# Exponentials by head and bank, first queries picked by TensorE, gates, keys and the last scatter moved: a fused two-layer kernel on one core

**Profiler page.** One profiled execution on the slowest core, in us unless ns is written; L12 is line 12 of the kernel. 1 busy time (PEld: TensorE's weight loads), 2 busy tenths in 40 slices (PEclk: granted clock), 3 DMA queues, 4 the chain that ended last, 5 costly groups with the idle time before them and its releaser, 6 DMA issues.

```text
span 473.1 us, 6970 instructions
## 1 busy us (share of the span) xinstructions
PE 372.5 (79%) x2596; PEld 311.5 (66%) x2596; DVE 285.3 (60%) x554; ACT 233.2 (49%) x408; POOL 143.4 (30%) x140
## 2 busy tenths in 40 slices
PE   0747673699999999999983377758897788999996
PEld 0525562699889898898982245436564446788985
DVE  3997874257558595664621645736765325678871
ACT  1755411457666666765544341325647641555651
POOL 2043315220536547214056000000002102556664
PEclk9886557689999999999996587959999969999998
DMA  8970601304573846689995359993101010000000
GB/s 254 389 278 3 211 0 48 119 24 147 140 244 57 243 150 159 203 262 116 131 234 98 94 103 182 130 121 26 52 5 51 7 42 1 0 12 22 15 24 22
DMA packets 52843, 52.28 MB, mean 111 GB/s; under 512 B 20564, under 2 KB 45446, under 8 KB 52808
## 3 DMA queue, kind: packets, MB, share of 16 engines
q1 hardware_dynamic: 49096, 47.10, 39.4%
q0 software_dynamic: 3712, 4.72, 5.7%
HBM read 40.43 MB, written 11.25 MB: 109 GB/s over the span
## 4 chain that ended last, share of the span: by engine, by line
PE 48%; DVE 19%; DMA 13%; ACT 6%; issue 6%; POOL 4%; SPq 2%; POOLq 0%; DVEq 0%; ACTq 0%
DMA residual_rows<-W,SM 4%; PE PS L1722 4%; PE PS L1724 4%; PE PS L1723 4%; PE PS L1930 3%; PE PS L1898 3%; PE PS L1864 3%; DMA q_packed<-max_rows 3%; PE PS L1741 2%; PE PS L1884 2%; ACT W L1034 2%; PE PS L1743 2%; PE PS L1742 2%; PE PS L1848 2%; DMA W<-in_ctx_dram 2%
## 5 line engine op out<-in xcount | busy, mean ns | idle before, releaser
L1722 PE MATMUL PS<-xT_high,w_high 128*128 128x288 f32 x224 | 67.8, 303 | 4.8 <-DVE SCR L1327 3.3
L1724 PE MATMUL PS<-xT_high,w_low 128*128 128x288 f32 x224 | 67.7, 302 | 0.0
L1723 PE MATMUL PS<-xT_low,w_high 128*128 128x288 f32 x224 | 67.5, 301 | 0.0
L711 POOL DMA_INDIRECT residual_rows<-W,SM x24 | 39.4, 1640 | 83.3 <-ACT W L933 61.4
L1327 DVE TENSOR_TENSOR SCR<-SCR,PS 128x288 f32<-128x288 f32 x56 | 25.3, 452 | 55.4 <-PE PS L1724 47.3
L1228 DVE TENSOR_TENSOR w_low<-W,w_high 128x896 fp32r<-128x896 f32 x48 | 55.3, 1160 | 0.0
L1449 DVE TENSOR_REDUCE SM<-PS 128x4 f32<-128x1024 f32 x32 | 38.5, 1220 | 27.6 <-PE PS L1864 27.6
L1722 PEld LDWEIGHTS PS<-xT_high,w_high 128*128 128x128 f32 x224 | 43.7, 195 | 5.2 <-DVE SCR L1327 3.5
L1034 ACT ACTIVATE W<-PS 128x1024 f32<-128x1024 f32 x32 | 32.8, 1024 | 28.8 <-PE PS L1884 28.7
L860 ACT ACTIVATE w_high<-W 128x896 fp32r<-128x896 f32 x48 | 45.0, 946 | 0.0
L913 ACT ACTIVATE SCR<-PS 128x288 f32<-128x288 f32 x56 | 23.1, 412 | 42.1 <-PE PS L1724 41.6
(11 more groups left out here) (274 smaller groups left out, 850.3 us busy)
## 6 DMA issues: line engine op xcount, KB each, us to landing
W<-in_L_ffn_w_dram SPq DMA_DIRECT2D x24, 896.0 KB, 8.3
k_packed<-key_parts SPq DMA_DIRECT2D x6, 512.0 KB
q_packed<-query_parts SPq DMA_DIRECT2D x12, 128.0 KB, 4.7
q_packed<-query_parts SPq DMA_DIRECT2D x6, 256.0 KB, 9.1
SCR<-inverses SPq DMA_DIRECT2D x12, 128.0 KB, 2.9
X<-in_x_dram SPq DMA_DIRECT2D x2, 512.0 KB, 4.2
W<-in_ctx_dram SPq DMA_DIRECT2D x1, 1024.0 KB, 9.0
residual_rows<-X SPq DMA_DIRECT2D x1, 1024.0 KB, 4.5
```

Of the source, the lines that this page charges most:

```text
L711: nc.gpsimd.indirect_dma_start(ACC_d[:, :], bass.IndirectOffsetOnAxis(ap=sc_i[0:n, col:col + 1], axis=0), ys[e % 2][0:n, c, :], None, comp ...
L1722: nc.tensor.matmul(dst, hi[:, block], xT_hi[e % 2][:, k, :], start=(k == 0), stop=False)
L1723: nc.tensor.matmul(dst, hi[:, block], xT_lo[e % 2][:, k, :], start=False, stop=False)
L1724: last = nc.tensor.matmul(dst, lo[:, block], xT_hi[e % 2][:, k, :], start=False, stop=(k == KD - 1))
```

**Old kernel.**

| | before |
|---|---|
| median of 3 runs | 471.84 us (470.02 to 472.25) |
| profiled execution, its own time | 474.87 us |
| its span in the profile | 473.1 us |
| mean granted TensorE clock | 0.884 |
| PE (TensorE matmul) busy | 372.5 us, 79% |
| PEld (weight load) busy | 311.5 us, 66% |
| DVE (VectorE) busy | 285.3 us, 60% |
| ACT (ScalarE) busy | 233.2 us, 49% |
| POOL (GpSimd) busy | 143.4 us, 30% |
| last expert's products end, queries, attention, maps | near 248, 264 to 286, 286 to 390, 390 to the end |

**Computes.**

```python
x = x + tanh(g_xattn[0]) * _L0_xattn_ref(_layernorm(x), ctx_2048)          # quantised product with the context
x = x + tanh(g_ffn[0]) * _L0_ffn_ref(_layernorm(x), gate_w, w1, w2, w3)    # 8 experts, top 2, M = 896
x = x + tanh(g_xattn[1]) * _L1_xattn_ref(_layernorm(x), ctx_2048, mask, norm_w, wq, wk, wv, wo, wg)
x = x + tanh(g_ffn[1]) * _L1_ffn_ref(_layernorm(x), A, B, W, bias)         # 64 maps of rank 16, top 4

def _L1_xattn_ref(hidden_states, memory_tokens, memory_mask, norm_w, wq, wk, wv, wo, wg):
    B, L, C = hidden_states.shape          # 4, 256, 256; NH = 16 heads of HD = 16
    x = rmsnorm(hidden_states, norm_w)
    q = (x @ wq.T).reshape(B, L, NH, HD)
    k = (memory_tokens @ wk.T).reshape(B, M, NH, HD)
    v = (memory_tokens @ wv.T).reshape(B, M, NH, HD)
    attn = jnp.einsum('blhd,bmhd->bhlm', q, k) * scale
    attn = jnp.where(memory_mask[:, None, None, :], attn, -jnp.inf)
    attn = jax.nn.softmax(attn, axis=-1)
    out = jnp.einsum('bhlm,bmhd->blhd', attn, v).reshape(B, L, C) @ wo.T
    gate = jax.nn.sigmoid(x @ wg.T)
    return gate * out
```

**Change tried.**

- `exps` takes two exponentials for a pair, one for each bank (each head), and `scores_T` fills and signals the two banks apart, with the plain scores of a later pair between them. `pv` and `out_product` are cut in pieces.
- `score_groups` goes from 3 to 1 for sequence 0, and from 2 or 3 and 2 or 1 to 2 for the next two; `AHEAD` goes from 4 to 5.
- For the first sequence the packed queries come from TensorE: a matrix `pick` of zeros and ones moves the rows, and ScalarE and VectorE copy the result into `Qp`. The second and third part of the queries still go through memory; the third is packed after the transfer of the first maxima. VectorE splits these two parts between the maxima of the first round.
- The 8 gate products are behind the first round of plain scores: 3 behind its last pair, 5 among the scores of sequence 1.
- The key halves are stored after the load of expert 4, and three of the six packing transfers stand between the loads of experts 5, 6 and 7.
- GpSimd's `prepare` (zero fills, widened wo) stands ahead of the scatter of expert 6 instead of expert 7, and the widening of the first values behind the last scatter. The transposes of wo stand before those of the queries.

```diff
-AHEAD = 4
+AHEAD = 5
...
 def pair_ahead(b, hp):
 
-    return (b + 1, AHEAD + hp) if hp < NP - AHEAD else (b + 2, hp - AHEAD)
+    return (b + 1, AHEAD + hp) if hp < NP - AHEAD else (b + 2, hp - (NP - AHEAD))
 
 
 def pair_banks(b, hp):
 
-    return (4 if b else 2) * (hp % 2)
+    return 4 * (hp % 2) if b else 2 * (1 - hp % 2)
...
-MAP_STEPS = {(B - 2, 5): 4, (B - 2, 6): 5, (B - 2, 7): 6, (B - 1, 1): 7, (B - 1, 2): 8}
-
-
-def score_groups(b, hp):
-
-    return (3, 2 + hp % 2, 2 - hp % 2)[b]
+MAP_STEPS = {(B - 2, 5): 4, (B - 2, 6): 5, (B - 2, 7): 6, (B - 1, 4): 7, (B - 1, 5): 8}
+OUT_STEPS = {(2, 0): (0,), (2, 1): (1,), (2, 2): (2, 3), (3, 1): (0,), (3, 2): (1, 2), (3, 3): (3,)}
+
+
+def score_groups(b):
+
+    return (1, 2, 2)[b]
...
+            def store_keys():
+
+                sp.wait_ge(s_kpart, KD)
+                for j in range(2):
+                    sp.dma_start(KP_d[j].rearrange("(c p) t -> p c t", p=P), k_halves[j]).then_inc(s_kpst, 16)
+
+            def pack_keys(n, i):
+
+                sp.wait_ge(s_kpst, 32)
+                sp.wait_ge(s_kvst, 48)
+                sp.dma_start(rows_of(Kp, i, n * HD, (n + 1) * HD), KP_d[K_PART[n]].rearrange("(h i d) t -> i d h t", i=2, d=HD)[i]).then_inc(s_kp, 16)
+
             for e in range(RAW, E_N):
                 sp.wait_ge(s_dn, JF * (e - RAW + 1))
                 load_expert(e)
-
-            sp.wait_ge(s_kpart, KD)
-            for j in range(2):
-                sp.dma_start(KP_d[j].rearrange("(c p) t -> p c t", p=P), k_halves[j]).then_inc(s_kpst, 16)
-            sp.wait_ge(s_kpst, 32)
-            sp.wait_ge(s_kvst, 48)
-            for n, j in enumerate(K_PART):
-                for i in range(2):
-                    sp.dma_start(rows_of(Kp, i, n * HD, (n + 1) * HD), KP_d[j].rearrange("(h i d) t -> i d h t", i=2, d=HD)[i]).then_inc(s_kp, 16)
+                if e == E_N - 4:
+                    store_keys()
+                if e == E_N - 3:
+                    pack_keys(0, 0)
+                    pack_keys(0, 1)
+                if e == E_N - 2:
+                    pack_keys(1, 0)
+            pack_keys(1, 1)
+            for i in range(2):
+                pack_keys(2, i)
...
+            store_queries(1, CHUNKS[1])
+            pack_queries(1, CHUNKS[1])
+            store_queries(2, CHUNKS[2])
+
             def max_rows(b):
 
                 sp.wait_ge(s_nmc, b + 1)
@@ -576,6 +602,7 @@
                         sp.dma_start(rows_of(Qp, i, ROWS_S + j, ROWS_S + j + 1)[:, :, bass.ds(b * S, S)], mT[i * NP:(i + 1) * NP, j, :].bitcast(F32)).then_inc(s_nmd, 16)
 
             max_rows(0)
+            pack_queries(2, CHUNKS[2])
...
-                pool.wait_ge(s_vr, 16)
-                widen_values(0)
...
-                if e == E_N - 1:
+                if e == E_N - 2:
                     prepare()
                 add(e)
                 if e + 4 < E_N:
                     fetch(e + 4)
-                if 1 <= e <= KD:
-                    key_parts(e - 1)
+                if e < KD:
+                    key_parts(e)
...
+            pool.wait_ge(s_vr, 16)
+            widen_values(0)
...
+            def first_queries(n, half):
+
+                act.wait_ge(s_fqp, n + 1)
+                rows = slice(half * ROW_HALF, half * ROW_HALF + ROWS_QK)
+                nc.scalar.activation(Qp[rows, 2 * n:2 * n + 2, 0:S], psum[4 + n % 2][rows, :].rearrange("p (h t) -> p h t", h=2), ACT.Copy).then_inc(s_fq0, 1)
+
+            copy_x3T(0)
+            root(6, OTHERS)
+            root_rms(7, OTHERS)
+            for c in range(KD):
+                query_high(0, c)
+            copy_x3T(1)
+            first_queries(0, 0)
+            first_queries(1, 0)
+            copy_x3T(2)
+            for c in range(KD):
+                query_high(1, c)
+            for n in (2, 3):
+                first_queries(n, 0)
+                first_queries(n, 1)
+            for c in range(KD):
+                query_high(2, c)
...
-                    act.wait_ge(s_ST, g + 1)
-                    if hp % 2 == 0 and (not isinstance(b, int) or g >= 4):
+                    if hp % 2 == 0 and g >= 4:
                         act.wait_ge(s_PV, b * 4 + hp // 2 - 1)
-                    nc.scalar.activation(probs[hp % 4].rearrange("p g m l -> p (g m l)"), PS[:, 2 * BANK:4 * BANK], ACT.Exp).then_inc(s_pt, 1)
-                    if hp == 0 and b:
+                    for i in range(2):
+                        act.wait_ge(s_ST, 2 * g + i + 1)
+                        nc.scalar.activation(probs[hp % 4][:, i, :, :].rearrange("p m l -> p (m l)"), psum[2 + i], ACT.Exp).then_inc(s_pt, 1)
+                    if hp == 1 and b:
                         copy_chunk(b - 1, 3, 1 - u)
-                    if hp % 2 == 0 and hp:
+                    if hp % 2 and hp > 1:
                         copy_chunk(b, hp // 2 - 1, u)
                     if (b, hp) in MAP_STEPS:
...
+            v.wait_ge(s_dn, JF * (E_N - 1))
+            nc.vector.memset(pick.bitcast(F32), 0.0).then_inc(s_pick, 1)
+            v.wait_ge(s_pick, 1)
+            nc.vector.tensor_copy(pick[:, :, 6 * HD:8 * HD].rearrange("p h (r d) -> p h r d", d=HD),
+                                  ident[:, :].rearrange("p (h d) -> p h d", d=HD).unsqueeze(2).to_broadcast([P, P // HD, 2, HD])).then_inc(s_pick, 1)
...
+            def first_queries_high_rows(n):
+
+                v.wait_ge(s_fqp, n + 1)
+                nc.vector.tensor_copy(Qp[ROW_HALF:ROW_HALF + ROWS_QK, 2 * n:2 * n + 2, 0:S],
+                                      psum[4 + n % 2][ROW_HALF:ROW_HALF + ROWS_QK, :].rearrange("p (h t) -> p h t", h=2)).then_inc(s_fq1, 1)
+
+            normalise(x3n, CHUNKS[1]).then_inc(s_x3n, 1)
+            for c in range(KD):
+                query_low(0, c)
+            normalise(x3n, CHUNKS[2]).then_inc(s_x3n, 1)
+            for n in range(2):
+                first_queries_high_rows(n)
...
             for hp in range(NP):
                 max_pair(0, hp)
+                if hp < KD:
+                    query_low(1, hp)
+                if KD < hp <= 2 * KD:
+                    query_low(2, hp - KD - 1)
             max_parts(0)
             max_copy(0)
...
+            def first_queries(n):
+
+                if n >= 2:
+                    pe.wait_ge(s_fq0, n - 1)
+                    pe.wait_ge(s_fq1, n - 1)
+                for hp in (2 * n, 2 * n + 1):
+                    c = hp // NC
+                    for k in range(4):
+                        h, at = (2 * hp + k // 2) % (P // HD), (6 - 2 * k) * HD
+                        last = nc.tensor.matmul(psum[4 + n % 2][:, (hp % 2) * S:(hp % 2 + 1) * S], pick[:, h, at:at + P],
+                                                q_parts[:, k % 2, c * B * S:c * B * S + S], start=(k == 0), stop=(k == 3))
+                last.then_inc(s_fqp, 1)
...
-            def scores_T(b, hp):
+            def scores_T(b, hp, i):
 
                 g = b * 8 + hp
                 if g:
-                    pe.wait_ge(s_pt, g)
+                    pe.wait_ge(s_pt, 2 * g - 1 + i)
+                rows = slice(i * ROW_HALF, i * ROW_HALF + ROWS_ST)
                 for m in range(TB):
-                    for i in range(2):
-                        rows = slice(i * ROW_HALF, i * ROW_HALF + ROWS_ST)
-                        last = nc.tensor.matmul(psum[2 + i][:, m * S:(m + 1) * S], Kp[rows, hp, b * S + m * P:b * S + (m + 1) * P],
-                                                Qp[rows, hp, b * S:(b + 1) * S], start=True, stop=True)
+                    last = nc.tensor.matmul(psum[2 + i][:, m * S:(m + 1) * S], Kp[rows, hp, b * S + m * P:b * S + (m + 1) * P],
+                                            Qp[rows, hp, b * S:(b + 1) * S], start=True, stop=True)
                 last.then_inc(s_ST, 1)
 
-            def pv(b, c):
-
-                pe.wait_ge(s_pt, b * 8 + 2 * c + 2)
-                if c == 0:
-                    pe.wait_ge(s_vw, b + 1)
-                if not isinstance(b, int) or b * 4 + c >= 1:
-                    pe.wait_ge(s_A, b * 4 + c)
-                for m in range(TB):
-                    for i in range(HC):
-                        r = 32 * i
-                        last = nc.tensor.matmul(psum[6][r:r + 32, 0:S], v_wide[:, m, c * HC + i, :],
-                                                probs[(2 * c + i // 2) % 4][:, i % 2, m, :], start=(m == 0), stop=(m == TB - 1))
-                last.then_inc(s_PV, 1)
+            def pv(b, c, m):
+
+                if m == 0:
+                    pe.wait_ge(s_pt, 2 * (b * 8 + 2 * c + 2))
+                    if c == 0:
+                        pe.wait_ge(s_vw, b + 1)
+                    if b * 4 + c >= 1:
+                        pe.wait_ge(s_A, b * 4 + c)
+                for i in range(HC):
+                    r = 32 * i
+                    last = nc.tensor.matmul(psum[6][r:r + 32, 0:S], v_wide[:, m, c * HC + i, :],
```

(132 more changed lines are left out.)

74 lines of the change are left out of this document (38 added, 36 removed).

**Effect.** The edit saved 2.9% of the run time.

| | before | after |
|---|---|---|
| median | 472.04 us (470.02 to 473.20, 4 runs) | 459.06 us (457.76 to 461.39, 4 runs) |
| ratio | | 0.9712, 95% interval 0.9667 to 0.9756 |
| profiled execution, its span | 474.87 us, 473.1 us | 461.39 us, 459.5 us |
| mean granted TensorE clock | 0.884 | 0.892 |
| PE busy | 372.5 us, 79% | 377.3 us, 82% |

The change made the kernel 13.0 us faster, 2.9%. Each experiment ran beside the kernel before on the same chip; in some, one or two of four executions ran some per cent slower at a lower clock, the ratios leave those out, and one kernel is left with two executions and no ratio.

A forecast was written before the change was run, and what follows sets the result against it. Where the change acts, round trips rather than one engine were taken to bound the kernel. Terms: 14 (earlier attention) + 2.5 (scatter) + 5 (halves) + 1 (borders) - 4 (given back) = 18.5 us gained, giving 453 us, range 445 to 464.

The forecast's parts named there:

- The round trip of the first queries: Before the attention: TensorE picks the rows instead of a trip through memory; first scores near 277, about 9 us earlier.
- The first maxima: Before the attention: maxima no longer share their transfer with the last packing; 3 to 4 us allowed instead of 8.18.
- The last scatter: Among the experts: moving GpSimd's preparation from before it is worth up to 4 us, 2.5 counted.
- The halved exponentials and the borders: In the attention: halves overlap with scores, 0.15 us a pair, 5 us in all; 1 us at the sequence borders.
- What is given back in sequence 0: Third part of the queries packed later and wanted earlier: 3 us of waiting lost in sequence 0.
- The end: After the attention: about 1 us lost, as the square root moves behind the last exponential.
- The prediction's slower case: Attention: one plain score for three lowers the clock; 30 us lost against 18.5 gained, 483 us; slower given 0.03.

**Why the prediction was right in direction and range, and where its sum went wrong.**

The forecast was 453 us (445 to 464), measured were 459.06 us; it counted 18.5 us of gain and 13.0 came.

**Main cause of the outcome.** The kernel is faster because the attention begins 18.6 us earlier (first exponential at 295.37 us instead of 313.92), through serial waits that were taken away, and not all of it arrives, because the third part of the queries, now packed behind the first maxima, stretches sequence 0 from 16.9 to 24.5 us. Both halves of this are measured: with the first queries sent through memory again the kernel lost 7.1 us, and with the third part's packing left out it took 448.21 us, 13.0 less than the changed kernel, and sequence 0 took 14.9 us.

**Where the sum went wrong.** The prediction had the attention start 16.5 us earlier, be 3 us shorter, and 1 us given back behind it: 18.5. In the two traces the start is 18.6 us earlier, the attention from its first to its last exponential is 6.8 us longer (74.8 against 68.0), and the part behind it is 1.8 us shorter: 13.6, of which the medians show 13.0. So the start was 2.1 us better than forecast, the end 2.8 us better, and the attention 9.8 us worse; the range held the result because the three errors partly cancel.

**The round trip of the first queries: right.** The prediction put the first scores 9 us earlier by picking. From the statistics of x to the first plain scores it was 21.9 us before and 12.2 after, 9.7 less. With the round trip put back TensorE waited 10.84 us again.

**The first maxima: right.** It allowed 3 to 4 us of transfer in place of 8.18. From their issue to the first exponential it was 11.15 us and is 7.4, 3.8 us less. The round of maxima in between took 17.6 us against 16.3 before. With 6.4 us from the earlier statistics this gives the 18.6.

**The last scatter: the place was right, the term too small, and the other reason missing.** The prediction gave 2.5 us to moving GpSimd's preparation away from the last scatter. x's statistics start 6.4 us earlier; 1.7 of this are the experts' stage, which ended that much earlier in this profiled execution (it ended between 243.75 and 247.76 us in the profiled executions of the runs) and which nothing ties to the change. The rest is the scatter's start: 6.4 us behind the weighing of the last expert's rows before and 1.2 after; from there to the statistics it is 0.5 us more than before, so the last scatter itself is no faster. The lines of the kernel before:

```profile
250.23 0.61 POOL L732 COPY W<-W 128x512 f32<-128x512 f32 x1
253.34 0.61 POOL L716 COPY W<-W 128x512 f32<-128x512 f32 x1 [2.50 <-DMA W<-values]
254.11 1.61 POOL L711 DMA_INDIRECT residual_rows<-W,SM  x1 [0.17 <-issue]
```

The rows were ready at 248.90 us. The preparation's fills ended at 250.84, 1.9 us later, and its last step, the widening of the values, kept the scatter back by 3.3 us more, 2.5 of them in a wait for the values' transfer. The move of the fills was not what paid: with the fills put back ahead of the last scatter the changed kernel took 457.77 us, no more than without. What frees them is a term that the prediction did not have, the keys packed in pieces. Packed at once they put 3 MB into the DMA engines, a scatter before the fills held GpSimd for 18.36 us, and the scatters landed in 7.3 us against 3.8; with fills and keys both put back, the stretch from the last expert's rows to x's statistics grew by 3.3 us against the fills alone. The move of the widening was not tried alone; and as the values' transfer stood behind the keys in SyncE's queue, which it held for 10.29 us against 0.47 in the changed kernel, part of its 2.5 us may be the keys' as well.

**The halved exponentials and the borders: about right in sum, not shown singly.** The prediction counted 5 us for the halves and 1 for the borders between sequences. With the third part's packing left out the attention took 61.75 us against 67.99 before, 6.2 less, with all that was moved within it. The prediction read 1.03 us in two pairs as TensorE's wait; that is the length of the exponential, and TensorE sat idle for 0.40 us there. Where the clock is 1.00 a pair takes 1.48 us against 1.77, 0.29 less and not the 0.15 that was counted, part of it through fewer repeats of the plain scores. With one exponential in the changed kernel it took 468.94 us, 8.8 more, but that is not what the halves gain over the kernel before: the plain scores stand between the two heads now, one exponential has to wait for them too, and a pair then takes 2.21 us at a clock of 1.00. The old order with one exponential was not tried within the changed kernel. Two halves cost ScalarE hardly more than the whole: 597 ns each, and 1.08 to 1.12 us for two in a row, against 1.02 for one of 1024 elements. The Trainium skill, "ScalarE: Activation LUTs", section "What ACT_TABLE_LOAD costs", gives a fixed 186 ns and 0.833 ns an element for such an instruction, by which a half is an estimated 612 ns, and an overlap of about 93 ns for instructions in a row; the trace agrees within 16 ns for the half and with 74 to 114 ns for the overlap.

**What is given back in sequence 0: the step that failed.** The prediction named the right mechanism, the third part of the queries packed later and wanted earlier, and priced it at 3 us. TensorE's wait alone was 5.9 us, and it is not the only cost of that transfer. The maxima of sequence 1, of which VectorE had all but the last step done at 300.4 us, are transposed by TensorE behind the wait, at 308.85 us, and are ready at 310.34. B's load, issued behind the packing, held SyncE's queue for 17.28 us (5.48 us with the packing left out), so they left at 311.39 us, and their four issues took 6.29 us instead of 2.72. Meanwhile TensorE made its pairs at a clock of 0.50, 2.1 to 2.2 us each, so that of all this only 0.89 us shows as a wait; with the clock repaired it was 3.34. Altogether sequence 0 took 7.6 us more than before the change and 9.6 more than without the packing.

**The end: the other sign.** The prediction gave back about 1 us at the end, where the square root moves behind the last exponential. Before, it stood in sequence 3 with two table loads, and two exponentials stood 3.95 us apart there instead of 1.6:

```profile
376.05 1.02 ACT L1034 ACTIVATE W<-PS 128x1024 f32<-128x1024 f32 x1 [0.21 <-PE PS L1884]
377.09 1.28 ACT L874 ACT_TABLE_LOAD   x1
378.39 0.30 ACT L874 ACTIVATE rstd<-mv,eps_ln 128x4 f32<-128x4 f32 x1
378.70 1.28 ACT L1034 ACT_TABLE_LOAD   x1
380.00 1.02 ACT L1034 ACTIVATE W<-PS 128x1024 f32<-128x1024 f32 x1
```

After the change sequence 3 is 2.6 us shorter, and the part behind the last exponential is 1.8 us shorter as well. The square root was not moved alone, so this is read from the trace and not shown by a run.

**The clock: present, and not the cause.** The prediction's slower case was that one plain score in place of three lets the granted clock fall, for 483 us. The clock did stay at 0.50 for 31 us, from 298 to 329, against 14 us before. It did not pay to repair that alone: with the plain scores of sequence 0 issued three times the clock was back at 317 us, and sequences 0 and 1 together took 42.1 us against 41.5; with the wait filled by repeats it was 1.00 from 303 to 316 us, and the kernel took 459.74 us, as sequence 0 then ended in the wait for the late maxima. In sequence 1 the clock does show: 16.9 us where it is low for half the stretch, 14.9 in the run without the packing, where it is 1.00 throughout. The Trainium skill, "TensorE: Matmul & The Clock Gate", section "HAM oscillation — how this bites in real kernels", describes a kernel whose waits for DMA lower the clock so that the next work starts at half rate. The trace agrees in part only: the work behind the wait of 5.9 us does run at 0.50, but the clock had fallen at 298.4 us, before that wait began.

**Single terms do not add up.** Undoing the picking cost 7.1 us and undoing the halves 8.8 us, of a gain of 13.0. With the packing in the way each of them leaves sequence 0 at 22.6 us, near the changed kernel's 24.5, so that the parts are worth something different in each surrounding. The changed kernel against the one before also takes in terms of the other sign, chiefly that packing.

**What to carry to other kernels.**

When a wait is moved forward, price what the same queue and the same DMA engines must now do in less time: a transfer that was hidden behind the old wait can become three new ones, for its data, for the engine that waits in order with other work behind it, and for the next transfers in the queue. A good probe is to leave the suspected transfer out and have the reader use data that is there. Test a low clock by keeping the engine busy, before it is blamed: here it lay side by side with a late transfer, and repairing it alone gave nothing. And when one part of a change is undone to price it, look at what the other parts have put in its way: one exponential cost more in the new order than it had in the old one.

**What the runs showed of the hardware that was not expected.**

- A busy TensorE does not bring the clock back at once: from 319 to 329 us it was busy for 10.00 us of 10.00 and the granted clock was 0.50, and 1.00 only from 329 on. It had fallen at 298.4 us, when TensorE had been busy for 1.67 of the last 2 us.
- A transfer's issue can hold its queue far longer than the work of issuing. B's two issues took 10.03 us in the kernel before, 17.28 behind the third packing and 5.48 without it, and four small issues of 8 KB took 6.29 us behind it and 2.7 to 3.6 where nothing large was ahead of them. The values' load took 10.29 us to issue behind the keys packed at once and 0.47 in the changed kernel.
- The packing of 256 KB pieces into 16 partitions each filled all 16 DMA engines (share 1.01 to 1.10) at 121 to 147 GB/s, in the run where B was loaded later.
